# Position-bias rows kept in four DRAM copies, and the strips read from them in turn

**Trace summary.** One profiled execution on the slowest core, in us unless ns is written; L12 is line 12 of the kernel. 1 busy time (PEld: TensorE's weight loads), 2 busy tenths in 40 slices (PEclk: granted clock), 3 DMA queues, 4 the chain that ended last, 5 costly groups with the idle time before them and its releaser, 6 DMA issues.

```text
span 90.3 us, 1953 instructions; the slowest of 8 cores (86.6 to 90.3 us)
## 1 busy us (share of the span) xinstructions
PE 80.2 (89%) x711; PEld 51.0 (57%) x711; DVE 57.6 (64%) x172; ACT 58.2 (64%) x87; POOL 41.4 (46%) x64
## 2 busy tenths in 40 slices
PE   4979999949988999999985999899969999899970
PEld 1324456436865867787773688676637334524450
DVE  1480153555698999484579379774689579575731
ACT  1403192598657976595884566788999497997210
POOL 7859405498986033333848924413020740055400
PEclk9999999995799999999999999999995699999999
DMA  1940289989899881000000000000000000000011
GB/s 41 128 156 5 21 54 123 218 264 398 189 257 354 257 325 61 7 0 0 4 7 0 4 0 0 7 0 0 0 0 0 0 0 11 0 0 0 0 35 31
DMA packets 3938, 6.67 MB, mean 74 GB/s; under 512 B 356, under 2 KB 1560, under 8 KB 3928
## 3 DMA queue, kind: packets, MB, share of 16 engines
q1 hardware_dynamic: 3808, 6.32, 27.6%
q10 hardware_dynamic: 120, 0.22, 2.0%
HBM read 6.36 MB, written 0.18 MB: 72 GB/s over the span
## 4 chain that ended last, share of the span: by engine, by line
PE 63%; ACT 13%; DVE 11%; DMA 6%; issue 3%; ACTq 1%; DVEq 0%
PE e_bank L890 12%; PE m_bank L901 10%; PE s_bank L1028 8%; PE s_bank L878 7%; DMA fir<-in_fir 6%; PE e_bank L1100 5%; ACT kept L445 4%; ACT hid L502 3%; DVE kept L561 3%; PE e_bank L843 3%; ACT probs_t L455 2%; PE e_bank L792 2%; PE s_bank L958 2%; PE m_bank L851 1%; PE s_bank L804 1%
## 5 line engine op out<-in xcount | busy, mean ns | idle before, releaser
L561 DVE CUSTOM_DVE_ANT_0 kept<-s_bank,strip 128x512 f32<-128x512 f32 x32 | 21.5, 689 | 12.0 <-PE s_bank L878 7.5
L890 PE MATMUL e_bank<-const_sb,kept 128*128 128x128 f32 x128 | 20.7, 288 | 1.8 <-ACT kept L445 1.8
L890 PEld LDWEIGHTS e_bank<-const_sb,kept 128*128 128x128 f32 x128 | 15.4, 147 | 6.0 <-issue 1.5
L445 ACT ACTIVATE kept<-kept,lowest 128x512 f32<-128x512 f32 x24 | 16.6, 720 | 2.1 <-DVE lowest L561 2.1
L502 ACT ACTIVATE hid<-e_bank 128x1024 f32<-128x1024 f32 (+1 forms) x17 | 15.9, 985 | 2.2 <-PE e_bank L1100 2.1
L878 PE MATMUL s_bank<-k_pack,q_rows 128*128 128x512 f32 x24 | 11.9, 497 | 0.0
L352 POOL TENSOR_SCALAR kept<-kept,lowest 128x512 f32<-128x512 f32 x8 | 5.5, 693 | 12.4 <-DVE lowest L561 12.4
L901 PE MATMUL m_bank<-probs_t,v_ext 128*32 128x128 f32 x256 | 9.7, 275 | 0.6 <-ACT probs_t L455 0.6
L455 ACT COPY probs_t<-e_bank 128x1024 f32<-128x1024 f32 x7 | 7.1, 1010 | 3.0 <-PE e_bank L890 3.0
L1028 PE MATMUL s_bank<-hid,small_sb 128*32 128x512 f32 (+1 forms) x64 | 8.7, 632 | 0.0
L1100 PE MATMUL e_bank<-h_pack,w_pack 64*128 64x256 f32 x64 | 7.9, 329 | 1.0 <-ACT hid L502 1.0
(11 more groups left out here) (161 smaller groups left out, 126.1 us busy)
## 6 DMA issues: line engine op xcount, KB each, us to landing
strip<-bias_rows SPq DMA_DIRECT2D x7, 514.0 KB, 12.6
small_sb<-in_small SPq DMA_DIRECT2D x1, 739.5 KB, 18.0
strip<-bias_rows SPq DMA_DIRECT2D x2, 257.0 KB, 6.9
w_raw<-in_w_rows SPq DMA_DIRECT2D x1, 512.0 KB, 14.9
x_all<-in_x_keys SPq DMA_DIRECT2D x2, 128.0 KB, 2.8
fir<-in_fir ACTq DMA_DIRECT2D x1, 192.0 KB, 5.1
const_sb<-in_const SPq DMA_DIRECT2D x1, 138.0 KB, 4.9
wqk_sb<-in_wqk SPq DMA_DIRECT2D x1, 128.0 KB, 4.7
```

Of the source, the lines that this page charges most:

```text
L445: nc.scalar.activation(row, row, ACT.Exp, bias=lowest[:, n, a:a + 1], scale=-1.0).then_inc(exp_done, 1)
L561: nc.vector.tensor_tensor_reduce(out=kept[:, n % KEPT, a, :], in0=s_bank[r % RINGS][:], in1=strip[:, 2 * p + a, t:t + S], scale=1.0, scala ...
L890: last = nc.tensor.transpose(e_bank[e % 2][:, (a * KT + j) * 128:(a * KT + j + 1) * 128], kept[:, n % KEPT, a, j * 128:(j + 1) * 128], ident)
```

**Starting point.**

- median of 3 runs: 92.18 us (91.06, 92.18, 92.38)
- the profiled execution: 92.07 us, span 90.3 us on core 2, the slowest
- spans of cores 0 to 7: 87.7, 89.7, 90.3, 87.8, 89.0, 88.7, 86.6, 89.3 us
- mean granted clock of cores 0 to 7: 0.981, 0.943, 0.962, 0.980, 0.962, 0.981, 1.000, 0.980
- median time from issue to landing of the first two strips, cores 0 to 7: 5.1, 7.0, 6.9, 3.9, 6.7, 5.0, 4.6, 6.7 us
- busy: TensorE, VectorE, ScalarE, GpSimd: 80.2, 57.6, 58.2, 41.4 us
- core 2, DMA in 10:11, 11:12, 12:13, 13:14 us: 8, 21, 80, 45 GB/s at a share of 0.34, 0.50, 1.12, 0.71

**Computes.**

```python
x = x + attention(layernorm(x))          # x: (4, 512, 128), 16 heads of 8
x = x + experts(layernorm(x))            # 16 experts of 64, the best 2 of each sub-token of 16

# attention, with a bias that depends on |i - j| alone
rel = abs(r[None, :] - r[:, None]) / (S - 1)
idx = clip(round(rel * 63), 0, 63)
pos_bias = einsum('ijf,hf->hij', table[idx], Wpos)      # table: FIR filters of a ramp
logits = einsum('bihd,bjhd->bhij', q, k) * scale + pos_bias[None]
attn = softmax(logits)
```

**Patch.** The DRAM tensor of the rows has four copies. Each of the three stores writes its third of all rows to all four, reading the same SBUF rows four times. In the reads of the first two heads partitions 0 to 31 use copy 0, 32 to 63 copy 1, and so on. In the reads of two heads pair p is read whole from copy p mod 4. The bytes read are the same as before; 192 KB are stored in place of 48 KB.

```diff
+COPIES = 4
...
-    bias_dram = nc.dram_tensor("bias_rows", (H, BIAS), f32, kind="Internal").ap()
+    bias_dram = nc.dram_tensor("bias_rows", (COPIES, H, BIAS), f32, kind="Internal").ap()
...
-                sp.dma_start(bias_dram[:, k * width:(k + 1) * width], bias_sb[32 * k:32 * k + H, :]).then_inc(bias_stored, 16)
+                sp.dma_start(bias_dram[:, :, k * width:(k + 1) * width].rearrange("n h x -> h n x"),
+                             bias_sb[32 * k:32 * k + H, :].unsqueeze(1).broadcast_to([H, COPIES, width])).then_inc(bias_stored, 16)
...
-                        rows = bias_dram[h:h + 1, :]
-                        sp.dma_start(strip[:, h, :], bass.AP(tensor=rows.tensor, offset=rows.offset, ap=[[QT, 128], [1, WS]])
+                        rows = bias_dram[0, h:h + 1, :]
+                        own = 128 // COPIES
+                        sp.dma_start(strip[:, h, :], bass.AP(tensor=rows.tensor, offset=rows.offset,
+                                                             ap=[[H * BIAS + QT * own, COPIES], [QT, own], [1, WS]])
                                      ).then_inc(first_strip_in[h], 16)
...
-                rows = bias_dram[2 * p:2 * p + 2, :]
+                rows = bias_dram[p % COPIES, 2 * p:2 * p + 2, :]
...
-            act.dma_start(bias_dram[:, BIAS // PARTS:2 * (BIAS // PARTS)], bias_sb[32:32 + H, :]).then_inc(bias_stored, 16)
+            act.dma_start(bias_dram[:, :, BIAS // PARTS:2 * (BIAS // PARTS)].rearrange("n h x -> h n x"),
+                          bias_sb[32:32 + H, :].unsqueeze(1).broadcast_to([H, COPIES, BIAS // PARTS])).then_inc(bias_stored, 16)
```

**Forecast.** TensorE was taken as the bound (80.2 us busy of 90.3); up to 0.8 us gained, less 0.1 for issues, gave 92.2 - 0.6, about 91.6, moved to 91.3 us because long-strip-wait cores were also the slow ones; range 90.0 to 92.7.

**Outcome.** Run time went up by 9.4%.

| | before | with the change |
|---|---|---|
| median | 92.28 us | 101.64 us |
| lowest to highest | 91.06 to 92.71 | 100.16 to 102.36 |
| ratio, with its 95% interval | | 1.094 (1.076 to 1.113) |
| span of the slowest core | 90.3 us (core 2) | 100.6 us (core 7) |

The kernel became 9% slower by the ratio, which is taken over undisturbed executions alone, and 10% by the medians. The profiled execution after (102.36 us) lies at the upper end of its runs.

A forecast was written before the change was run, and what follows sets the result against it.

The forecast's parts named there:

- The strips were to get faster: First strips on core 2: four copies take landing after issue from 6.9 to about 4.5 us.
- What made the strips slow: At 10 to 14 us, DMA engines well occupied at only 8 to 80 GB/s: 128 readers of one 3 KB row hinder each other.
- The fourfold stores: Before the strip reads start: storing 192 KB instead of 48 KB adds 0.3 to 0.5 us.
- The 0.1 us for longer issues: Issuing the changed DMAs takes longer, taking 0.1 us off the gain of up to 0.8 us.
- ScalarE's copy of the last keys: On core 2 it holds ScalarE until 18.43 us, so at most 0.5 of VectorE's 2.53 us first-strip wait counts.
- The same sum: Core 2: first tile (16.77 plus 0.69) is ready about 1 us before ScalarE turns to the exponents, after 18.43.
- The way to the other side: Fourfold stores take 2 us more, reads gain nothing, strips pass ScalarE's slack: about 93.6 us; slower by over 2% had 0.08.

**Why the prediction was wrong.**

The main cause of the 9% is the shape of the first two reads, not the copies. Their source pattern now begins with a dimension of 4 (the copies) ahead of 32 partitions, and such a read behaves as if it ran on 4 DMA engines instead of 16. With that shape given to these two reads in the old kernel, with one copy and plain stores (each group of partitions starts a few values late there, so that part of the bias of the first two heads is off), the time was 100.73 us against 92.29 us (ratio 1.102). With the reads put back to 128 partitions from one copy, and the rest of the change kept, it was 92.32 us. With the outermost dimension made 32, and each copy still read by 32 partitions, it was 92.47 us.

That the number of groups is what counts is shown by its dose. In the old kernel with the first reads in 4, 8 and 16 groups the time was 100.7, 96.4 and 92.2 us, and over the eight cores VectorE's second tile followed its first after 4.3 to 4.8, 1.5 to 2.8 and 0.6 to 1.1 us. On one core served early in each, the mean busy share of the 16 DMA engines in the fourth microsecond after the issue was 0.22, 0.54 and 0.96. The Trainium skill states the rule on its page "DMA: Bandwidth & Descriptors", in the section "Why a DMA increments its semaphore by 16 and not by 1": the number of engines is the largest up to 16 that divides the slowest dimension of both patterns. These runs agree with it. The count of engines is worked out from these times and mean shares; the load of each single engine was not seen.

Step by step:

- **The strips were to get faster, from 6.9 to about 4.5 us, as four copies relieve one row. This is the step that failed, in two ways.** The prediction counted the bytes and the places they are read from, and took for granted that the pieces are spread over the DMA engines as before. They were not: on the slowest core the second strip took 16.6 us from issue to use. And the relief itself hardly exists. With four copies and a good shape the first strips landed after 5.2 us on the mean of the eight cores, 5.7 us before, and the time did not move (ratio 1.002, 0.995 to 1.009). With the same fourfold stores and all partitions reading one copy it was 5.3 us, so the four copies made 0.1 us of it.
- **What made the strips slow was misread.** The low rate of 8 to 80 GB/s beside busy DMA engines on core 2 was put down to 128 readers of one 3 KB row. But core 0 of the same execution, with the same reads of one row, moved 99 to 210 GB/s in the same four microseconds. With four copies one core of each neighbouring pair still had its first strips after 3.7 to 4.2 us and the other after 6.4 to 6.7 us, and in the kernel before they came after 3.9 to 5.1 and 6.7 to 7.0 us. The slower landing goes with the core of the pair and not with the one row. It is not the same in every execution: with fourfold stores and plain reads two pairs had 5.3 to 5.6 us on both cores. What in the pair does it was not tested.
- **The fourfold stores were to cost 0.3 to 0.5 us before the reads start.** Undersized, and without effect: they land after 2.2 to 2.5 us instead of 1.5 to 1.7 us, and alone they made 91.89 us of 92.29 us (ratio 0.997, 0.991 to 1.004). The 0.1 us for longer issues was also small: the two first reads take 1.22 us to issue instead of 0.81 us.
- **ScalarE's copy of the last keys was to hide most of the wait for a strip.** This held for the size it was meant for. With the copies dealt out partition by partition a core waited 3.12 us for its first strip, and its exponents still began at 18.71 us, right behind the key copy at 18.01 us. The same sum should have been turned round: it covers about 1 us beyond the old wait. Strips that come at 20.8 and 27.9 us are far past it. There VectorE started its fourth tile 11.0 us later than before, and 10.3 us of that stood in the span at the end.
- **The way to the other side that was named was the wrong one.** It let the fourfold stores cost 2 us and ended at 93.6 us. The way that the time took was in the diff all the same: a read whose outermost dimension went from 128 to 4.

What carried the delay on: behind the two late strips TensorE was 1.45 us busy in the 6 us from 22 to 28 us, and in the 6 us after that, with work again, it was still granted 0.50 of its clock. On core 2 of the old kernel the stretch from 22 to 28 us had 5.31 us of work at 0.85. How much of the loss the slower clock is was not measured by itself.

**What to carry to other kernels.**

When a DMA's access pattern gets a new dimension, look at the outermost one of source and destination before anything else. With 4 there the second of two such reads came 4.1 to 7.1 us after the first, with 8 there 1.5 to 2.8 us; with 16, 32 or 128 it came at most 1.53 us after. If several copies or regions are to be read, put the partitions outermost and the choice of the copy inside: with 32 outermost and 4 inside the kernel took 92.47 us, the other way round 101.64 us. And before a row is called contended, compare neighbouring cores: where one is quick and the other slow with the same pattern, copies of the row were no cure here.

**What the runs showed of the hardware.**

- Two reads of 128 pieces of 2,056 bytes each, one behind the other: in 4, 8 and 16 outer groups of one row the second was used 4.3 to 4.8, 1.5 to 2.8 and 0.6 to 1.1 us after the first. If an engine has 32 or 16 of the pieces, that is about 0.14 us for a piece on the cores shown (an estimate). In the changed kernel, with 4 groups from 4 copies, it was 4.1 to 4.6 us on the quicker cores and 5.7 to 7.1 us on their neighbours; why the neighbours were slower there than with one copy was not tested.
- The mean busy share of the 16 DMA engines in the fourth microsecond after the issue, on cores served first, was 0.22 to 0.26 with 4 groups, 0.48 to 0.62 with 8, and 0.74 to 0.99 with 16.
- Between neighbouring cores (0 and 1, 2 and 3, and so on) the strips came unevenly in the kernel before: 5.1 and 7.0, 6.9 and 3.9, 6.7 and 5.0, 4.6 and 6.7 us. In each pair the core that issued its reads earlier after its own start (9.5 against 9.6, 9.2 against 10.0, 9.5 against 9.6, 9.4 against 9.8 us) had them sooner. The bad shape widened this to 3.6 to 5.5 us at the first tile, 16.62 and 22.14 us on cores 0 and 1.
- Three stores that write each row four times, 192 KB in all, took about 0.7 us more to land than 48 KB.
